# Attention kernel on eight cores: projection products dealt out by columns, maxima one block less ahead, group 1's first weights requested before the stacks

### Which function is being tuned?

```python
# x: (2, 1024, 1024); 32 heads of 32; adapter of 10 rows
def attn_a(x, w_attn, w_proj, adapter_wte, gating):
    q, k, v = split(einsum('btc,oc->bto', x, w_attn))      # per head: (T, 32)
    q, k = rope(q), rope(k)
    attn = softmax(causal(q @ k.T / sqrt(32)))
    y = attn @ v
    _, ak, av = split(einsum('btc,oc->bto', adapter_wte, w_attn))
    y = y + gating * softmax(q @ ak.T / sqrt(1024)) @ av
    return y @ w_proj.T
x = x + attn_a(layernorm(x), ...)     # the stage that the change touches
x = x + ffn(layernorm(x), ...)        # base matrix, sparsemax router, 8 low-rank experts
x = x + attn_b(layernorm(x), ...)     # 8 heads of 16
x = x + ffn(layernorm(x), ...)
```

### Which lines change?

The maxima run 17 blocks ahead in place of 18, and their rows are stored one step later. The 24 products of each half of a projection are no longer dealt out evenly over its steps: each goes to the step that has the fewest columns of scores, maxima, values and products so far. The values' two halves have 7 steps each in place of 5, and the adapter's work moves to fit. Ahead of the groups, the request for group 1's query weights stands before the first stacks, and that group's first products are dealt out two to a block over 12 blocks.

```diff
-        self.lead = self.n + 6
+        self.lead = self.n + 5
...
-        PROJECT_AT = {Q0: range(41, 48), Q1: range(0, 7), K0: range(7, 14), K1: range(14, 21), V0: range(25, 30), V1: range(30, 35)}
-        KEYS_VALUES_AT, TURN_KEYS_AT = range(21, 25), 26
-        SCORES_AT, TURN_V_AT = (36, 37), (38, 39)
-        COPY_OUT_AT = {0: Q0, 7: Q1, 14: K0, 21: K1, 30: V0, 35: V1}
-        ADAPTER_EVICT, ADAPTER_OUT_AT = 25, (37, 38)
+        PROJECT_AT = {Q0: range(41, 48), Q1: range(0, 7), K0: range(7, 14), K1: range(14, 21), V0: range(24, 31), V1: range(31, 38)}
+        KEYS_VALUES_AT, TURN_KEYS_AT = range(21, 24), 25
+        SCORES_AT, TURN_V_AT = (33, 39), (38, 41)
+        COPY_OUT_AT = {0: Q0, 7: Q1, 14: K0, 21: K1, 31: V0, 38: V1}
+        ADAPTER_EVICT, ADAPTER_OUT_AT = 24, (34, 40)
...
-        ADAPTER_KEYS_DVE, VALUES_AT = 27, (39, 40)
+        ADAPTER_KEYS_DVE, VALUES_AT = 26, (39, 42)
...
+        def step_columns(k):
+
+            (_, s0, s1), (_, m0, m1, _), (_, v0, v1) = (HA.main[(k + 1) % HA.n], HA.max[(k + HA.lead) % HA.n],
+                                                        HA.main[(k - HA.lag) % HA.n])
+            return s1 - s0 + m1 - m0 + 2 * (v1 - v0)
+
+        def shares(slots):
+
+            count = dict.fromkeys(slots, 0)
+            for _ in range(PROJECTION):
+                k = min(slots, key=lambda k: step_columns(k) + HALF * count[k])
+                count[k] += 1
+            return count
+
+        PROJECT_SHARE = {job: shares(slots) for job, slots in PROJECT_AT.items()}
...
-        def pe_job_step(pe, products, slots, k):
-
-            at, n = slots.index(k), len(slots)
-            for _ in range(PROJECTION * at // n, PROJECTION * (at + 1) // n):
+        def pe_job_step(pe, products, count):
+
+            for _ in range(count):
...
-                        pe_job_step(pe, products, PROJECT_AT[job], k)
+                        pe_job_step(pe, products, PROJECT_SHARE[job][k])
...
-                if (k + 5) % HA.n == 0 and ((k + 5) // HA.n < 4 or more):
-                    sp_max_rows(sp, g, (k + 5) // HA.n, last=not more)
+                if (k + 4) % HA.n == 0 and ((k + 4) // HA.n < 4 or more):
+                    sp_max_rows(sp, g, (k + 4) // HA.n, last=not more)
...
+            sp_a_weights(sp, 1, 0)
             for part in range(2):
                 for h in range(3):
                     sp_stack(sp, 0, h, first=True, parts=(part,))
-            sp_a_weights(sp, 1, 0)
...
-        FIRST_QUERIES_AT = range(4, HA.lead)
+        FIRST_QUERIES_AT = range(HA.lead - PROJECTION // 2, HA.lead)
...
-                    pe_job_step(pe, early, FIRST_QUERIES_AT, v)
+                    pe_job_step(pe, early, 2)
```

More of the change, by code:

```diff
@@ L825, in pe_a_adapter_keys_values @@
                     pe.wait_ge(a_vt_in, 2)
-            n = 2 * CC // steps
-            for part, c in [divmod(i, CC) for i in range(step * n, (step + 1) * n)]:
+            n = 2 * CC
+            for part, c in [divmod(i, CC) for i in range(step * n // steps, (step + 1) * n // steps)]:
                 for m, (x, a) in enumerate(PRODUCTS):
```

### Where does the old version spend its time?

The page is one execution under the profiler, slowest core; times in us unless marked ns, Lnnn a source line. Parts: engine busy times, 40 slices in busy tenths (PEclk is TensorE's granted clock), DMA queues, the critical chain, the costliest instruction groups (busy, mean ns, idle before and its releaser), DMA issues.

```text
span 1130.7 us, 15637 instructions; the slowest of 8 cores (1120.9 to 1130.7 us)
## 1 busy us (share of the span) xinstructions
PE 1032.1 (91%) x5304; PEld 786.4 (70%) x5304; DVE 750.8 (66%) x1826; ACT 568.6 (50%) x1175; POOL 309.5 (27%) x189
## 2 busy tenths in 40 slices
PE   2967999999999999999999987889997999998858
PEld 2755777777767777777777754558885888876647
DVE  7735757867867777777777689862574325827752
ACT  4503657767666766666677585761212010217610
POOL 2113332543533524425325102050041000014310
PEclk9989899999999999999999998899998999997969
DMA  7042134243253252343432351627202003125101
GB/s 243 1 103 73 29 88 98 72 106 80 67 124 76 67 128 58 95 105 80 105 75 75 67 128 52 198 69 266 75 1 74 1 4 127 74 54 110 57 1 37
DMA packets 39469, 94.47 MB, mean 84 GB/s; under 512 B 13502, under 2 KB 14558, under 8 KB 39390
## 3 DMA queue, kind: packets, MB, share of 16 engines
q1 hardware_dynamic: 39102, 92.43, 30.3%
q0 software_dynamic: 288, 1.05, 0.2%
HBM read 47.09 MB, written 10.44 MB: 51 GB/s over the span
## 4 chain that ended last, share of the span: by engine, by line
PE 68%; DVE 12%; SPq 6%; ACT 5%; DMA 4%; issue 4%; POOL 1%; ACTq 0%; DVEq 0%; POOLq 0%
PE banks L802 16%; PE banks L1823 14%; PE banks L702 8%; PE banks L587 5%; PE banks L653 4%; SPq L639 3%; PE banks L455 2%; DMA kst<-srck_lo 2%; PE banks L829 2%; PE banks L2057 2%; PE banks L2162 2%; PE banks L1813 2%; ACT prob_hi L674 2%; DVE prob_lo L681 1%; PE banks L2131 1%
## 5 line engine op out<-in xcount | busy, mean ns | idle before, releaser
L665 ACT ACTIVATE banks<-banks 128x512 f32<-128x512 f32 (+3 forms) x384 | 184.7, 481 | 145.4 <-PE banks L656 77.0
L681 DVE TENSOR_TENSOR prob_lo<-banks,prob_hi 128x512 fp32r<-128x512 f32 (+3 forms) x384 | 211.1, 550 | 16.2 <-ACT prob_hi L674 15.6
L674 ACT CAST prob_hi<-banks 128x512 fp32r<-128x512 f32 (+3 forms) x384 | 185.1, 482 | 8.3
L614 DVE CUSTOM_DVE_ANT_0 banks<-banks,mask_max 128x384 f32<-128x384 f32 (+3 forms) x256 | 126.1, 493 | 77.4 <-PE banks L587 76.5
L587 PE MATMUL banks<-kst,qst 96*128 96x512 f32 (+3 forms) x384 | 154.3, 402 | 14.0 <-DMA kst<-srck_lo 9.2
L653 PE MATMUL banks<-qst,kst 98*128 98x512 f32 (+3 forms) x384 | 139.8, 364 | 10.6 <-DVE prob_lo L681 8.4
L802 PE MATMUL banks<-xt_hi,wq_hi 128*128 128x512 f32 x336 | 135.9, 405 | 9.0 <-POOL wq_lo L1029 7.7
L702 PE MATMUL banks<-prob_hi,vst 128*66 128x512 f32 (+3 forms) x384 | 134.4, 350 | 5.2 <-ACT y_out L717 4.4
L617 DVE TENSOR_REDUCE m_part<-banks 128x1 f32<-128x512 f32 x128 | 88.2, 689 | 73.8 <-PE banks L587 73.7
L802 PE MATMUL banks<-xt_lo,wq_hi 128*128 128x512 f32 x336 | 134.6, 401 | 0.0
L802 PE MATMUL banks<-xt_hi,wq_lo 128*128 128x512 f32 x336 | 134.6, 400 | 0.0
(11 more groups left out here) (279 smaller groups left out, 1956.9 us busy)
## 6 DMA issues: line engine op xcount, KB each, us to landing
wq_raw<-w_qkv_dram SPq DMA_DIRECT2D x24, 512.0 KB, 3.9
X<-x_in_dram SPq DMA_DIRECT2D x8, 1024.0 KB, 9.3
qst<-srcq_hi SPq DMA_DIRECT2D x64, 128.0 KB, 2.4
kst<-srck_hi SPq DMA_DIRECT2D x64, 128.0 KB, 2.4
w_raw<-w_base_dram SPq DMA_DIRECT2D x12, 512.0 KB, 5.9
qst<-srcq_lo SPq DMA_DIRECT2D x32, 128.0 KB, 2.4
kst<-srck_lo SPq DMA_DIRECT2D x32, 128.0 KB, 2.4
y<-y_out SPq DMA_DIRECT2D x64, 64.0 KB, 2.0
```

Of the source, the lines that this page charges most:

```text
L614: dve.tensor_tensor_reduce(out=scores, in0=scores, in1=mask_max[:, HALF - (k1 - k0):HALF], scale=1.0, scalar=LOWEST, op0=ALU.add, op1=ALU. ...
L665: act.activation(scores, scores, ACT.Exp, scale=SCALE_A).then_inc(SA.exp_done, 1)
L674: act.copy(phl[0][:, u % HA.ring, 0:q1 - q0], main_bank(u)[:, 0:q1 - q0]).then_inc(SA.hi_done, 1)
L681: dve.tensor_tensor(phl[1][:, u % HA.ring, 0:q1 - q0], main_bank(u)[:, 0:q1 - q0], raw(phl[0][:, u % HA.ring, 0:q1 - q0]), ALU.subtract).t ...
```

### How fast was the old version?

| of the profiled execution | |
|---|---|
| its own time | 1132.52 us |
| span of its slowest core, core 4 | 1130.7 us |
| spans of all cores | 1120.9 to 1130.7 us |
| busy: TensorE, its weight loads | 1032.1, 786.4 us |
| busy: VectorE, ScalarE, GpSimd | 750.8, 568.6, 309.5 us |
| chain that ended last: PE, DVE, SPq, ACT | 68%, 12%, 6%, 5% |
| a projection product, L802, 512 columns | 400 to 405 ns |
| a block of maxima on VectorE, L614 and L617 | 493 and 689 ns |
| L639, a DMA of a stack, from issue to landing | 2.4 us |
| TensorE busy in 160 to 200, 200 to 240, 280 to 320 us | 39.75, 39.40, 37.92 us of 40 |
| VectorE busy in 680 to 720 us (last group) | 39.24 us of 40 |
| granted clock in 60 to 80 and 120 to 640 us | 0.81 and 0.94 to 1.00 |

### What was expected?

TensorE was taken to bound the stretch that the change touches, so only its waits could be saved. The terms 8 + 7 - 1.5 - 0.7 gave about 13 us, so 1120.5 us, 8 times in 10 between 1115 and 1128.

### Faster or slower?

Slower: a run takes 1.3% more time than it did.

The changed kernel takes 1146.81 us (median of 4 runs, 1145.18 to 1150.27) against 1132.78 us for the kernel before in the same comparison (4 runs): a ratio of 1.0127, 95% interval 1.0099 to 1.0155. It is 14 us slower. Its profiled execution took 1146.12 us, with a span of 1144.3 us on core 6.

The account below looks back on a forecast made before the run.

Parts of the forecast that it names:

- two savings: At the start, 8 us from the earlier weights request; at waits for the next group's stack, 7 us.
- The request for group 1's weights ahead of the stacks, 8 us at the start: At the start: the 7.7 us wait goes, the clock staying up gives 1.5 us, VectorE's maxima take back about 1 us.
- Most of the 9.2 us of waits for the next group's stack end, 7 us: TensorE's 7 waits for the next group's stack: asked one step later, most end in time, saving 7 us.
- Three steps are enough for the rows; 1.5 us are lost where the queue is full: Maxima's rows to the stack: three steps suffice; only where SyncE's queue is full the 1.8 us wait grows by perhaps 1.5.
- One more block in the last group, 0.7 us: Last group, short of slack on VectorE: it gets one more block, costing 0.7 us.
- The rival: rows 1 us late at all 31 head changes, 1149 us: At all 31 later head changes, rows 1 us late: 31 us lost against 15 saved, about 1149 us; slower 0.05.
- Dealing the products out gives nothing by itself: TensorE's products dealt out by columns: the same matmuls move to other steps, none is removed, so nothing gained by itself.

### Why was the prediction wrong?

The prediction was 1120.5 us, faster by about 13 us, and the kernel took 1146.81 us, 14 us slower. Its two savings are there in part. The step that failed is the cost of running the maxima one block less ahead: it was put at 1.5 us for rows that come late and 0.7 us for one more block, because the prediction looked only at whether an event moved by one step still met its deadline, and put at nothing what it would now run beside. Measured, the two collisions that it brought cost some 16 and 9 us.

**The main cause.** One block less ahead moved two small events by one step, each into the time of something large. With both put right and all else of the change kept, the kernel took 1123.04 us, 1.1% less than the kernel before (ratio 0.9891, interval 0.9834 to 0.9948), where the change as it was had 1.0127.

- *The join of maxima ran into GpSimd's add, some 16 us.* VectorE joins a head's two sets of maxima (128x4) in 0.16 us. In step 6 of groups 1 to 7 the join of the second head now began 0.1 to 0.3 us after GpSimd's add of 128x1024 elements, held until the add ended, 2.11 to 2.26 us in all, and VectorE's next low part came late for TensorE's steps 8 and 9. With GpSimd made to wait for the join, and nothing else altered, the ratio went from 1.0127 to 0.9984, and groups 1 to 6 from 487.9 to 476.0 us. Both inputs of the join are in SBUF, and so are those of the add. The Trainium skill, "SBUF — State Buffer", section "Who interferes with whom", says that a VectorE instruction with two SBUF inputs contends with a GpSimd instruction that reads SBUF, that the ports they share are an exclusive lock and the order of issue decides which of them blocks, and that a VectorE instruction with at most one SBUF input, outside its two-port modes, does not contend. By that rule the join cannot go on before the add is done, and the trace agrees: each of the seven joins ended within 0.03 us of the add. The low parts, with one input in PSUM, kept their 0.69 us beside the add in the kernel before.
- *The maxima's rows went behind seven loads, some 9 us.* A head's maxima go by DMA as two rows of 4 KB into the stack from which TensorE makes its scores. In the last group's step 20 SyncE issues seven loads of 512 KB for the adapter. The rows were issued one step ahead of them before and right behind them now, and the last one landed 10.45 us after its issue, where the loads themselves took a median of 9.0 us; TensorE waited 8.9 us. With the rows issued first in that step the kernel took 1138.89 us, and the last group 83.9 us in place of 91.7.

**The request for group 1's weights ahead of the stacks, 8 us at the start.** Right in kind, and too large. The 7.7 us wait went, and the first result came 5.8 us earlier in the changed kernel, 6.6 us with the request moved alone. The term left out that GpSimd would now split the weights while VectorE still turned queries and keys: VectorE's 128x512 operation took 2.12 us in place of 0.69, the stacks left some 2.4 us later, and TensorE waited 1.7 us for the first. After that wait its products started 0.43 us apart in place of 0.24, until 79 us, at a granted clock of 0.57 and 0.58 in 72 to 76 and 76 to 80 us: the clock that was to be saved fell after another gap. With the split made to wait for VectorE that gap was gone and the granted clock was 1.00 over the same stretch (1.00 is 2.4 GHz, 0.50 is 1.2 GHz); the first result came 10.1 us earlier, and the kernel took 1124.99 us (ratio 0.9919).

**Most of the 9.2 us of waits for the next group's stack end, 7 us.** Right in kind, and somewhat too large. On the slowest core of each kernel 9.2 us in 7 waits became 3.0 us in 4; by the medians of the eight cores, 7.4 us became 2.9.

**Three steps are enough for the rows; 1.5 us are lost where the queue is full.** The slack was read rightly, if from a stack's landing time of 2.4 us; where the kernel before waited for a row it had taken 1.8 to 2.6 us. Over groups 1 to 6 (60 to 660 us) the wait for rows grew from 1.8 to 2.5 us. What failed is that the queue was judged by its full places in the groups seen, and the last group's own program was not read: its loads of step 20 stand ahead of the rows of that step in the program's text.

**One more block in the last group, 0.7 us.** With both collisions put right, the last group took 81.5 us against 81.0 before.

**The rival: rows 1 us late at all 31 head changes, 1149 us.** The time came out close to it, and for another reason, so that is luck. The rows were very late once, by 8.9 us.

**Dealing the products out gives nothing by itself.** Not so for the change's new steps as a whole. With the dealing out and the moved steps kept and the maxima 18 blocks ahead again, the kernel took 1149.33 us. Total work is the same, but three products fewer stand ahead of the step in which TensorE first needs the next stack, and it waited 16.3 us for it in place of 8.4 (core 0); a join also fell into GpSimd's split of weights, for some 2 us, three to six times on each core. Since the change with both collisions put right took 1123.04 us, the shorter lead is what makes the moved steps bearable. What the dealing out by columns does without the moved steps was not tried.

That the kernel with both collisions put right lands within the predicted range does not show each term of the sum: the start gave less than was counted. The kernel before also had a smaller hold, which the prediction did not see and the shorter lead removed: the third head's join took 1.1 us in groups 0 to 6, beside a turn of GpSimd.

### What carries over to other kernels?

When a change moves an event by one step, list what else is issued in the new step, on its own queue and on the engines beside it, in every kind of group, the first and the last too; enough slack to the deadline says nothing about that. A VectorE instruction of 0.16 us with both inputs in SBUF can cost 2 us if it starts just behind a long GpSimd instruction that reads SBUF, so order the two by a semaphore whenever the GpSimd one has slack. Put small transfers that someone waits for ahead of large ones in a step's issue order.

### What did the runs show of the hardware?

- A VectorE `tensor_tensor` of 128x4 with both inputs in SBUF took 2.09 to 2.28 us beside a GpSimd add of 2.4 us that had begun 0.1 to 0.3 us earlier (seven times on each core of the changed kernel), 1.06 to 1.10 us beside a GpSimd instruction of 1.3 us that had begun 0.2 us earlier (the kernel before), and 0.16 us without. The 128x512 one took 2.12 us beside the split of weights, and 0.69 us without.
- GpSimd pays too: at the start its cast and split of the weights took 1.58 and 2.72 us beside VectorE's work on SBUF operands, and 1.04 and 2.40 us after it.
- A 4 KB row issued behind seven loads of 512 KB on the same queue landed after 10.45 us; where the kernel before waited for such a row, it had taken 1.8 to 2.6 us.
